# The third norm of the last two batches moved to VectorE, and the last up product in two column halves

## The edit

For batches 6 and 7 ScalarE now makes only the logarithm and the exponential of the norm. The Newton step (four operations on 128x1) and the normalised tile are made by VectorE (`normalise3_end`), as subtract and multiply in one operation, so that the negated mean and the shift fall away there. ScalarE's list around it changes order: `normalise3(6)` comes first, and `copy_f(4)` comes behind `copy_xt(7, 3)`. The last up product (batch 7) is computed as two products of 256 columns, each in a PSUM bank of its own, each with its own addition on VectorE and its own output transfer of 128 KB.

```diff
--- before.py
+++ after.py
@@ -286,7 +286,11 @@
     b_scores, b_turned = (TQ, TE), Sp
-    z_of, f_of = [b_z] * END + [TQ], [Lp] * END + [TE]
+    z_of, f_of = [b_z] * END + [TQ], [Lp] * END
+    f_halves = (TE, Sp)
+    LAST = B - 2
+    norms3 = lambda b: 7 * min(b, LAST) + 2 * max(b - LAST, 0)
+    moments_done = lambda b: 3 * min(b, LAST) + 2 * max(b - LAST, 0)
 
@@ -409,6 +413,7 @@
     c15_ok = sem("c15_ok")
+    norm_end = sem("norm_end")
     h3T_lo_end_ok = sem("h3T_lo_end_ok")
@@ -496,11 +501,13 @@
                 sp.wait_ge(fin_ok, b + 1)
-            else:
-                sp.wait_ge(fin_end_ok, 1)
-            sp.dma_start(out[b], fin[:, b % 2, :]).then_inc(stored[b % 2], 16)
-        for done in stored:
-            sp.wait_ge(done, 16 * B // 2)
+                sp.dma_start(out[b], fin[:, b % 2, :]).then_inc(stored[b % 2], 16)
+        for half in range(2):
+            cols = slice(half * HID // 2, (half + 1) * HID // 2)
+            sp.wait_ge(fin_end_ok, half + 1)
+            sp.dma_start(out[END][:, cols], fin[:, END % 2, cols]).then_inc(stored[END % 2], 16)
+        for i, done in enumerate(stored):
+            sp.wait_ge(done, 16 * (B // 2 + (i == END % 2)))
 
@@ -782,7 +789,10 @@
         def tokens(b):
-            pe.wait_ge(h3_ok, b + 1)
+            if b < LAST:
+                pe.wait_ge(h3_ok, b + 1)
+            else:
+                pe.wait_ge(norm_end, 5 * (b - LAST) + 5)
             if b:
@@ -836,9 +846,7 @@
         def begin_up(b):
-            if b == END:
-                pe.wait_ge(xsub_ok, NT * B)
-            elif b:
+            if b:
                 pe.wait_ge(fs_ok, b)
@@ -849,6 +857,22 @@
             low_parts(f_of[b], zgT_hi_of[b], zgT_lo_of[b], 1).then_inc(f_ps, 1)
+
+        def up_end():
+            pe.wait_ge(xsub_ok, NT * B)
+            pe.wait_ge(xt_ok, NT * B)
+            pe.wait_ge(zT_ok, B)
+            pe.wait_ge(zT_lo_ok, B)
+            for half, to in enumerate(f_halves):
+                cols = slice(half * HID // 2, (half + 1) * HID // 2)
+                for c in range(C):
+                    pe.matmul(to[:, 0:HID // 2], zgT_hi_end[:, c, :], wq_hi[1][:, c, cols], start=(c == 0), stop=False)
+                for c in range(C):
+                    pe.matmul(to[:, 0:HID // 2], zgT_hi_end[:, c, :], wq_lo[1][:, c, cols], start=False, stop=False)
+                for c in range(C):
+                    mm = pe.matmul(to[:, 0:HID // 2], zgT_lo_end[:, c, :], wq_hi[1][:, c, cols], start=False,
+                                   stop=(c == C - 1))
+                mm.then_inc(f_ps, 1)
 
@@ -933,8 +957,7 @@
         end_up(END - 1)
-        begin_up(END)
-        end_up(END)
+        up_end()
 
@@ -1178,8 +1201,10 @@
             act.activation(ln3[:, :], ve3[:, :], ACT.Ln).then_inc(norm3, 1)
-            act.wait_ge(norm3, 7 * b + 1)
+            act.wait_ge(norm3, norms3(b) + 1)
             act.activation(y3[:, :], ln3[:, :], ACT.Exp, scale=-0.5).then_inc(norm3, 1)
+            if b >= LAST:
+                return
             act.wait_ge(norm3, 7 * b + 2)
@@ -1313,11 +1338,11 @@
 
+        normalise3(END - 1)
         copy_xt(END, 2)
-        copy_f(END - 3)
-        normalise3(END - 1)
         copy_z(END - 2)
         copy_xt(END, 3)
+        copy_f(END - 3)
         copy_h3T(END - 1)
@@ -1615,13 +1640,16 @@
             dve.bn_stats(st3[:, :], xs[:, b, :]).then_inc(moments3, 1)
-            dve.wait_ge(moments3, 3 * b + 1)
+            dve.wait_ge(moments3, moments_done(b) + 1)
             dve.bn_aggr(mv3[:, :], st3[:, :]).then_inc(moments3, 1)
-            dve.wait_ge(moments3, 3 * b + 2)
+            dve.wait_ge(moments3, moments_done(b) + 2)
             if b:
-                dve.wait_ge(norm3, 7 * b)
-            dve.tensor_scalar(nm3[:, :], mv3[:, 0:1], -1.0, None, ALU.mult).then_inc(moments3, 1)
-            dve.wait_ge(moments3, 3 * b + 3)
+                dve.wait_ge(norm3, norms3(b))
+            if b > LAST:
+                dve.wait_ge(norm_end, 5 * (b - LAST))
+            if b < LAST:
+                dve.tensor_scalar(nm3[:, :], mv3[:, 0:1], -1.0, None, ALU.mult).then_inc(moments3, 1)
+                dve.wait_ge(moments3, moments_done(b) + 3)
             dve.tensor_scalar(ve3[:, :], mv3[:, 1:2], EPS, None, ALU.add).then_inc(ve3_ok, 1)
@@ -1668,11 +1696,26 @@
 
-        def finish_end():
-            dve.wait_ge(f_ps, B)
+        def normalise3_end(b):
+            k = 5 * (b - LAST)
+            dve.wait_ge(norm3, norms3(b) + 2)
+            dve.tensor_tensor(nta3[:, :], y3[:, :], y3[:, :], ALU.mult).then_inc(norm_end, 1)
+            dve.wait_ge(norm_end, k + 1)
+            dve.tensor_tensor(ntb3[:, :], nta3[:, :], ve3[:, :], ALU.mult).then_inc(norm_end, 1)
+            dve.wait_ge(norm_end, k + 2)
+            dve.tensor_scalar(ntc3[:, :], ntb3[:, :], -0.5, 1.5, ALU.mult, ALU.add).then_inc(norm_end, 1)
+            dve.wait_ge(norm_end, k + 3)
+            dve.tensor_tensor(rs3[:, :], y3[:, :], ntc3[:, :], ALU.mult).then_inc(norm_end, 1)
+            dve.wait_ge(norm_end, k + 4)
+            dve.wait_ge(h3T_ps, b)
+            dve.tensor_scalar(h3[:, :], xs[:, b, :], mv3[:, 0:1], rs3[:, 0:1], ALU.subtract, ALU.mult).then_inc(norm_end, 1)
+
+        def finish_end(half):
+            cols = slice(half * HID // 2, (half + 1) * HID // 2)
+            dve.wait_ge(f_ps, B + half)
             dve.wait_ge(stored[END % 2], 16 * (END // 2))
-            dve.scalar_tensor_tensor(out=fin[:, END % 2, :], in0=f_of[END][:, :], scalar=SCALING, in1=xs[:, END, :],
-                                     op0=ALU.mult, op1=ALU.add).then_inc(fin_end_ok, 1)
+            dve.scalar_tensor_tensor(out=fin[:, END % 2, cols], in0=f_halves[half][:, 0:HID // 2], scalar=SCALING,
+                                     in1=xs[:, END, cols], op0=ALU.mult, op1=ALU.add).then_inc(fin_end_ok, 1)
 
@@ -1735,9 +1778,11 @@
         xsum(NT * B - 1)
+        normalise3_end(END - 1)
         lo_zT(END - 2)
...
         stats3(END)
+        normalise3_end(END)
         choose_mark(END - 1)
@@ -1746,7 +1791,8 @@
         lo_zT(END)
-        finish_end()
+        finish_end(0)
+        finish_end(1)
 
```

## The program it belongs to

```python
x = x + _L0_attn_ref(_layernorm(x), ...)
x = x + _L0_xattn_ref(_layernorm(x), ctx_4096, ctx_4096, ...)
x = x + _L0_ffn_ref(_layernorm(x), ...)      # the "third norm"

def _L0_ffn_ref(x, A_w, B_w, Wq_w, keys):
    q = jnp.einsum('bsd,rd->bsr', x, Wq_w)
    scores = jnp.einsum('bsr,er->bse', q, keys)
    top_vals, top_idx = jax.lax.top_k(scores, TOP_K)
    top_w = jax.nn.softmax(top_vals, axis=-1)
    gate = jnp.sum(jax.nn.one_hot(top_idx, NUM_EXPERTS) * top_w[..., None], axis=-2)
    z = jnp.einsum('bsd,nd->bsn', x, A_w)               # down product
    z_gated = z * gate (per expert)
    out = jnp.einsum('bsn,on->bso', z_gated, B_w) * SCALING   # up product
```

## Baseline

| what | value |
|---|---|
| time, median of 3 runs | 889.28 us (889.0 to 891.36) |
| the profiled execution | 884.26 us, span 882.5 us |
| TensorE busy (PE) | 834.2 us, 95% of the span |
| VectorE busy (DVE) | 653.7 us, 74% |
| GpSimd busy (POOL) | 558.1 us, 63% |
| ScalarE busy (ACT) | 525.0 us, 59% |
| end of the last VectorE addition | 879.98 us |

### Profiler output for the unedited kernel

The page is one execution under the profiler, slowest core; times in us unless marked ns, Lnnn a source line. Parts: engine busy times, 40 slices in busy tenths (PEclk is TensorE's granted clock), DMA queues, the critical chain, the costliest instruction groups (busy, mean ns, idle before and its releaser), DMA issues. The chain is left out here.

```text
span 882.5 us, 15397 instructions
## 1 busy us (share of the span) xinstructions
PE 834.2 (95%) x4956; PEld 684.5 (78%) x4956; DVE 653.7 (74%) x1276; ACT 525.0 (59%) x1386; POOL 558.1 (63%) x557
## 2 busy tenths in 40 slices
PE   4699999999999999999999999999999997899887
PEld 3688888888888888888888888888887864456555
DVE  7646878677777877787778686868787889877743
ACT  2655566566665656565656475756565545765763
POOL 0456766767676767685767685858586734755451
PEclk9999999999999999999999999999999999999999
DMA  7511011111100110011011101010101000000000
GB/s 246 150 35 48 13 50 37 31 29 38 37 25 25 36 38 25 25 36 37 25 27 47 37 13 48 25 37 13 49 1 49 1 1 1 1 13 13 13 25 36
DMA packets 26783, 31.68 MB, mean 36 GB/s; under 512 B 2624, under 2 KB 15168, under 8 KB 26704
## 3 DMA queue, kind: packets, MB, share of 16 engines
q1 hardware_dynamic: 26704, 30.70, 11.6%
HBM read 28.59 MB, written 2.10 MB: 35 GB/s over the span
## 5 line engine op out<-in xcount | busy, mean ns | idle before, releaser
L1764 POOL TENSOR_TENSOR qr<-qs,cst 128x512 f32<-128x512 f32 x64 | 83.1, 1299 | 148.5 <-ACT qs L1040 148.5
L1040 ACT ACTIVATE qs<-bank 128x512 f32<-128x512 f32 x64 | 38.3, 598 | 120.7 <-PE bank L570 120.7
L568 PE MATMUL bank<-wq_hi,hT_hi 128*128 128x512 f32 x256 | 109.5, 428 | 0.0
L1048 ACT ACTIVATE eq<-qs,qmx 128x128 f32<-128x128 f32 x256 | 99.7, 399 | 14.1 <-DVE qmx L1418 14.1
L635 PE MATMUL bank<-wo_hi,oF 128*128 128x512 f32 x256 | 104.6, 408 | 0.0
L570 PE MATMUL bank<-wq_hi,hT_lo 128*128 128x512 f32 x256 | 101.1, 395 | 0.0
L636 PE MATMUL bank<-wo_lo,oF 128*128 128x512 f32 x256 | 100.7, 393 | 0.0
L569 PE MATMUL bank<-wq_lo,hT_hi 128*128 128x512 f32 x256 | 100.1, 391 | 0.0
L1418 DVE TENSOR_REDUCE qmx<-qs 128x4 f32<-128x512 f32 x64 | 43.8, 685 | 74.9 <-ACT qs L1040 74.9
L529 PE MATMUL bank<-wkv_hi,hT_hi 128*128 128x256 f32 x256 | 87.2, 341 | 8.2 <-ACT v L989 3.5
L1757 POOL TENSOR_TENSOR qswap<-qs,cst 128x256 f32<-128x256 f32 x128 | 91.7, 739 | 0.0
(11 more groups left out here) (212 smaller groups left out, 2330.9 us busy)
## 6 DMA issues: line engine op xcount, KB each, us to landing
raw<-in_Wq SPq DMA_DIRECT2D x32, 256.0 KB, 2.8
raw<-in_Wo SPq DMA_DIRECT2D x32, 256.0 KB, 2.7
xs<-in_x SPq DMA_DIRECT2D x8, 256.0 KB, 4.6
raw<-in_Wk SPq DMA_DIRECT2D x16, 128.0 KB, 2.3
raw<-in_Wv SPq DMA_DIRECT2D x16, 128.0 KB, 2.8
ctx_sb<-in_ctxT SPq DMA_DIRECT2D x4, 512.0 KB, 7.1
out_x<-fin SPq DMA_DIRECT2D x8, 256.0 KB, 2.0
raw<-in_AT SPq DMA_DIRECT2D x4, 256.0 KB, 2.6
```

The costliest lines, as they stand in the source:

```text
L568: pe.matmul(Qp[:, :], hi[c], wq_hi[k % 2][:, c, :], start=(c == 0), stop=False)
L1048: op = act.activation(eq[:, g, :], qs[:, g, :], ACT.Exp, bias=qmx[:, g:g + 1], accum_out=qsm[:, g:g + 1])
L1764: pool.tensor_tensor(qr[:, :, :], qs[:, :, :], table(K_COS, GRP), ALU.mult).then_inc(qrope_a, 1)
```

## A guess before measuring

The prediction took a chain over all engines in the last 30 us, for which TensorE waits, as the bound. 1.7 + 1.3 - 0.15 - 0.13 + 0.34 + 0.2 = 3.2 us won gave 886.1 us, range 884.8 to 887.9.

## On the chip

New time over old: 0.9969, so close to no change.

The changed kernel takes 886.0 us, median of 8 runs (884.07 to 888.4), and the kernel before, run beside it, 889.0 us (887.19 to 891.36, 8 runs). The ratio is 0.9969, with a 95% interval of 0.9955 to 0.9983: some 2.8 us, or 0.31%, faster.

A forecast was written before the change was run, and what follows sets the result against it.

The forecast's parts named there:

- the largest term: At batch 6's norm: the gating of batch 5 stops waiting behind that norm on ScalarE, 1.7 us won.
- Batch 7's norm, 1.3 us won: Batch 7's norm, all on the chain: ScalarE's steps and tile give way to VectorE's, 2.61 less 1.30 us.
- Batch 6's norm, 1.7 us won: Of 1.86 us ahead of GpSimd's gating of batch 5, 1.7 us go, as ScalarE copies the gated input earlier.
- VectorE makes the tile in time: At batch 6's norm: VectorE makes the normalised tile in a gap, so the 1.7 us won there stands.
- Batch 6's selection delays ScalarE's copies, 0.15 us lost: Selection of batch 6's experts starts behind batch 7's tile and delays ScalarE's copy of that tile transposed, 0.15 us lost.
- The halves: Last up product in 256-column halves: matmuls lose 0.13 us, the addition wins 0.34 us, the transfer 0.2 us.
- the case in which the time would have risen: The halves' 24 matmuls run one by one at 0.28 us, 4.0 us more than before: about 890.1 us.
- 0.60 and 0.36 for the two sides of it: Chances for the whole kernel: faster by over 0.3% 0.60, within 0.3% 0.36.

## Looking back

### Why the prediction was right, and where a step of it missed

The prediction was 886.1 us, with a range of 884.8 to 887.9 us; the kernel takes 886.0 us. The forecast of the direction and of the path held, and of its six terms one was clearly off. Its terms add up to 3.26 us, which it gave as 3.2; by the traces they come to 2.84 us. That the two times agree to 0.1 us is in part luck: the largest term was some 0.5 us too high, and the kernel before, from whose 889.28 us it counted down, took 889.0 us in the runs beside the changed one.

**The main cause of the gain is that the Newton step and the tile of both norms left ScalarE on a chain over all engines that ends the kernel.** With the two norms and ScalarE's order changed and the last up product left whole, the last 33.13 us of the kernel (from the start of GpSimd's softmax product before the last one, called the common mark) shrank to 30.69 us, 2.44 of the 2.84 us that the whole change won there. With batch 7's norm alone they shrank by 1.19 us, and batch 6's norm, with ScalarE's order, added 1.25 us.

- *Batch 7's norm, 1.3 us won*: right. From the residual that the norm starts from to the end of the tile it took 5.03 us before and 3.72 us after, 1.31 us less. Five ScalarE steps of 0.30 us, a tile of 0.82 us and VectorE's negated mean of 0.17 us gave way to four VectorE steps of 0.17 us and a tile of 0.56 us. TensorE's waiting matmuls ended just ahead of the tile, so nearly all of it reached the end: with this norm alone changed, 1.19 us.
- *Batch 6's norm, 1.7 us won, because GpSimd's gating of batch 5 no longer waits behind it and VectorE makes the tile in time, in a gap*: the first half was right, and the step that missed is that VectorE makes the tile in time. GpSimd's gating followed its last softmax product by 0.14 us instead of 1.89 us. But VectorE's tile took 1.44 us instead of 0.58 us, and the last product of the Newton step ahead of it 0.71 instead of 0.16 us, so that the tile's transposes began 5.82 us behind the common mark, 0.08 us later than before (5.74 us). The term was 1.22 us, not 1.7. What made the tile slow was GpSimd: with the tile moved to a moment in which GpSimd did nothing it took 0.55 us and the product 0.16 us. The held tile cost at least 0.36 us: with the tile on ScalarE instead, behind the copy of the gated input, the part behind the common mark took 29.93 us against 30.29 us. How much of the remaining 0.1 us is the product, still held in that kernel (0.71 us), stays open. The gap was one in VectorE's own list; the earlier gating that the change itself brought had filled it on GpSimd's side. The 0.58 us that was counted for the tile is a mean of eight tiles of another norm, of which one, beside a product of GpSimd, took 0.95 us.
- *ScalarE's new order by itself*, which had no term of its own, accounts for about a third of batch 6's part: with the order alone, and the norm left on ScalarE, 0.42 us were won.
- *Batch 6's selection delays ScalarE's copies, 0.15 us lost*: right; ScalarE's copy of batch 7's transposed tile ended 2.35 us behind the tile instead of 1.82 us, and between the tile and the last up product 0.13 us were lost.
- *The halves: 0.13 us lost on TensorE, 0.34 us won in the addition, an estimated 0.2 us in the transfer*: 0.14 us lost, 0.26 us and 0.32 us won. The halves' matmuls followed each other by 0.12 us, so the case in which the time would have risen did not come. The addition of 256 columns took 0.42 us, not half of 0.69 us. The halves alone, put into the kernel before, shortened the part behind the common mark by 0.46 us.

A rule of the Trainium skill, page "SBUF — State Buffer", section "Who interferes with whom", fits the held tile. There the Trainium skill says that VectorE shares one of its two pairs of memory ports with GpSimd, and that an operation of VectorE with two inputs in that memory contends with one of GpSimd that reads it. The Trainium skill also says there that `tensor_scalar` can run in a two-port mode, in which it contends with GpSimd, and that whoever issues first has the pair while the other waits for the whole instruction. The trace agrees for the product with two inputs (0.71 us, ended 0.03 us behind GpSimd's) and for the tile (1.44 us); the 128x1 step with one input took its usual 0.15 us beside GpSimd, and no run here shows whether it enters that mode. On the order the trace of the kernel before agrees: a tile recorded 0.17 us ahead of GpSimd's product took 0.46 us, and the product 1.20 instead of 1.05 us. In the changed kernel the tile's start stands only 0.08 us ahead of GpSimd's and the tile was the one to wait, so recorded starts this close do not tell who issued first.

The timed change, 0.31%, lies at the edge of the 0.3% to which the chances were given, as 0.60 and 0.36 for the two sides of it said.

### What to carry to other kernels

Before work is moved to an idle engine, look at what its neighbour will be doing at that moment after the change, not before it: here the change itself brought GpSimd's product next to VectorE's tile, and 1.44 us stood where 0.58 us was counted. Before a mean is taken for a price, look at its single cases and at what stood beside the longest. The Newton step of a norm, on one column, costs steps in a chain, not data: five steps of 0.32 us against four of 0.19 us, so it belongs to the engine with the shortest step. And when two traces differ ahead of the change, measure both from a common event behind which only the change differs.

### What the runs showed of the hardware

The granted clock of TensorE falls in some executions in places that the change doesn't touch. In the trace of the changed kernel 256-column matmuls follow each other by 0.12 us up to 35.59 us and by 0.21 us from 35.88 us on; TensorE had waited 2.01 us up to 29.65 us and 1.74 us up to 34.53 us. The granted clock was 0.83 and 0.66 in the two stretches of 10 us around it, means between its two levels of 2.4 and 1.2 GHz, and 1.00 in the same stretches of the kernel before. There TensorE had waited 2.01 and 1.75 us at the same places and went on at 34.53 us as well, so these waits alone do not tell the two apart. What this fall cost can be read off: the 448-column matmul that waits 1.12 us for ScalarE's `dec` started at 46.84 us before and at 51.05 us in the changed kernel, 4.21 us later, of the 6.94 us by which this trace came later to the common mark (GpSimd's softmax product before the last one). There are other falls between 720 and 770 us, in stretches of 10 us to 0.80 at the lowest, and to 0.85 in the trace before; they are the likely source of the rest, which was not added up.

A wait of 1.93 us on TensorE, made by moving VectorE's tile ahead of the last softmax sum, was followed by stretches of 2 us at 0.62 and 0.53 of the clock, in and just behind which three groups of matmuls took 1.74 us more than in the changed kernel at 1.00; a wait of 1.79 us at the same place, with ScalarE's order alone changed, left the clock at 1.00. What tells the two apart was not tried.

A tile of 128x512 f32 that VectorE normalises in one operation ended 0.28 to 0.29 us behind GpSimd's instruction wherever it was held by it: three times in the trace of the kernel before (0.64 to 0.95 us long) and once in the changed kernel (1.44 us). In three other places of the trace before, the tile began 0.16 or 0.17 us ahead of GpSimd's softmax product, took 0.46 us, and the product took 1.20 us instead of 1.05 us.
